# A one-column clear on GpSimd behind each indirect transfer of a vision tower with routed experts

### What does this kernel compute?

```python
router_probs = jax.nn.softmax(router_logits, axis=-1)        # 64 experts
topk_p, topk_i = jax.lax.top_k(router_probs, K)              # K = 6
topk_p = topk_p / (jnp.sum(topk_p, axis=-1, keepdims=True) + 1e-09)
...
expert_in = jnp.zeros((E, C + 1, D), x.dtype).at[se, safe_slot].set(x_flat[st])
...
hg = jnp.einsum('ecd,efd->ecf', expert_in, w_gate)
hu = jnp.einsum('ecd,efd->ecf', expert_in, w_up)
expert_out = jnp.einsum('ecf,edf->ecd', jax.nn.silu(hg) * hu, w_down)
...
sparse = jax.ops.segment_sum(fg[:, None] * expert_out.reshape(-1, D), dst, num_segments=N + 1)[:N]
return shared_out + sparse.reshape(B, S, D)
```

### What was edited?

A tile `pause` of 128 partitions and 24 columns is added. Behind each indirect transfer in `scatter` and in `spread`, GpSimd writes zeros to one column of it; nothing reads the tile. The last clear of a group raises the semaphore `paused`, and the next group waits for it before its transfers. The transfers and all the rest are unchanged.

```diff
+    pause = sb("pause", [128, TG * TOPK])
...
-... "idxy_r", "yo_r",
+... "idxy_r", "yo_r", "paused",
...
                 p.wait_ge(n["row_r"], g + 1)
                 p.wait_ge(n["goal_r"], g + 1)
                 p.wait_ge(n["idx_r"], g + 1)
+                after(p, n["paused"], g)
                 p.nop(nofuse=True)
                 for j in range(nj):
                     for k in range(TOPK):
                         p.indirect_dma_start(
                             xed[:, :], bass.IndirectOffsetOnAxis(ap=idxs[:, slot, j, k:k + 1], axis=0),
                             xr[:, slot, j, :], None).then_inc(scat[slot], 16)
+                        gap = p.memset(pause[:, TOPK * j + k:TOPK * j + k + 1], 0.0)
+                gap.then_inc(n["paused"], 1)
 
             def spread(q, slot, rnd):
                 p.wait_ge(n["idxy_r"], q + 1)
                 p.wait_ge(n["yo_r"], q + 1)
+                p.wait_ge(n["paused"], GR + q)
                 p.nop(nofuse=True)
                 for j in range(TG):
                     p.indirect_dma_start(
                         ytk[:, :], bass.IndirectOffsetOnAxis(ap=idxy[:, slot, j:j + 1], axis=0),
                         yo[:, slot % ES, j, :], None)\
                         .then_inc(yo_out[slot % ES], 16)
+                    gap = p.memset(pause[:, j:j + 1], 0.0)
+                gap.then_inc(n["paused"], 1)
```

More of the change, by code:

```diff
@@ L1037, in back @@
                  "early_v", "early_p", "late_v", "late_p", "tab_ready", "tail_z",
-                 "xet_done", "xeT_r", "geu_done", "the_r", "ae_r", "hh_r", "ht_done", "hT_r", "dn_done", "match_r", "found_r", "gi_r", "idxy_r", "yo_r",
+                 "xet_done", "xeT_r", "geu_done", "the_r", "ae_r", "hh_r", "ht_done", "hT_r", "dn_done", "match_r", "found_r", "gi_r", "idxy_r", "yo_r", "paused",
                  "h4k_in", "add1_r", "add2_r", "add3_r", "ot_r"):
```

### What does the profiler show before the change?

How to read it: one execution, slowest core, us unless ns; L and a number is a source line. 1 busy time by engine, 2 the same in 40 slices (tenths; PEclk the granted TensorE clock), 3 DMA queues, 4 the chain that set the end, 5 groups by cost and what they waited for, 6 DMA issues and landing times. The chain is left out here.

```text
span 3460.1 us, 62954 instructions
## 1 busy us (share of the span) xinstructions
PE 2557.4 (74%) x14076; PEld 1894.9 (55%) x14077; DVE 2183.4 (63%) x7761; ACT 1571.9 (45%) x4283; POOL 2436.6 (70%) x2518
## 2 busy tenths in 40 slices
PE   5999995777776777777677467877878777877772
PEld 4877773444443444444344246766667666766661
DVE  5999997567666766676676544444444444577773
ACT  5988885444444444344344223333333333333331
POOL 5777771067777777777777777777777777777774
PEclk8999997565566655565666578788897988787875
DMA  8888781122323323323223244444444444799984
GB/s 303 273 272 271 263 269 69 33 87 93 104 91 99 95 90 98 95 91 101 90 92 102 79 121 132 127 126 115 111 112 111 112 112 112 233 303 305 306 280 163
DMA packets 401886, 522.43 MB, mean 151 GB/s; under 512 B 65596, under 2 KB 329490, under 8 KB 390514
## 3 DMA queue, kind: packets, MB, share of 16 engines
q1 hardware_dynamic: 318546, 373.60, 36.1%
q0 software_dynamic: 83232, 147.75, 12.3%
HBM read 257.02 MB, written 264.08 MB: 151 GB/s over the span
## 5 line engine op out<-in xcount | busy, mean ns | idle before, releaser
L1098 POOL DMA_INDIRECT xed<-xr,idxs x1014 | 1001.5, 988 | 438.4 <-issue 302.6
L1107 POOL DMA_INDIRECT ytk<-yo,idxy x1080 | 1054.5, 976 | 332.1 <-issue 327.5
L1497 ACT ACTIVATE yo<-wide,gi 128x128 f32<-128x128 f32 x1080 | 308.7, 368 | 836.5 <-DMA ytk<-yo,idxy 778.2
L1357 PE MATMUL wide<-wdt,hT 64*128 x2160 | 375.2, 324 | 173.8 <-DVE hT L1848 171.9
L1839 DVE SCALAR_TENSOR_TENSOR ae<-the,bank 128x256 f32<-128x256 f32 x270 | 113.5, 420 | 585.0 <-ACT the L1488 583.4
L1339 PE MATMUL bank<-wgu,xeT 128*128 x2160 | 370.0, 325 | 129.4 <-ACT xeT L1482 127.0
L1357 PEld LDWEIGHTS wide<-wdt,hT 64*128 64x128 f32 x2160 | 316.1, 222 | 224.7 <-issue 221.4
L1339 PEld LDWEIGHTS bank<-wgu,xeT 128*128 128x128 f32 x2160 | 329.5, 233 | 173.0 <-issue 171.8
L1272 PE MATMUL wide<-xn,e 128*128 128x128 f32 (+3 forms) x1024 | 250.8, 365 | 43.3 <-ACT e L1425 43.3
L594 POOL TENSOR_TENSOR weff<-w,gam 128x384 f32<-128x384 f32 x338 | 269.0, 830 | 10.0 <-DMA tokb<-in_tokb 8.8
L1261 PE MATMUL bank<-xnT 128*128 128x169 f32 (+1 forms) x512 | 203.3, 525 | 41.9 <-ACT xnT L1415 41.9
(11 more groups left out here) (334 smaller groups left out, 4996.5 us busy)
## 6 DMA issues: line engine op xcount, KB each, us to landing
xin<-xed SPq DMA_DIRECT2D x1080, 74.0 KB
ytk<-zeros SPq DMA_DIRECT2D x42, 1536.0 KB, 9.7
yg<-ytk SPq DMA_DIRECT2D x42, 1536.0 KB, 7.7
xs<-in_xcol SPq DMA_DIRECT2D x42, 1280.0 KB, 6.7
ytk<-yo,idxy POOLq DMA_INDIRECT x1080
xed<-xr,idxs POOLq DMA_INDIRECT x1014, 2.4
H<-in_ximg SPq DMA_DIRECT2D x4, 2704.0 KB, 21.9
h1d<-H SPq DMA_DIRECT2D x42, 256.0 KB, 9.5
```

Of the source, the lines that this page charges most:

```text
L1098: p.indirect_dma_start(xed[:, :], bass.IndirectOffsetOnAxis(ap=idxs[:, slot, j, k:k + 1], axis=0), xr[:, slot, j, :], None).then_inc(scat[ ...
L1107: p.indirect_dma_start(ytk[:, :], bass.IndirectOffsetOnAxis(ap=idxy[:, slot, j:j + 1], axis=0), yo[:, slot % ES, j, :], None)\
L1357: last = pe.matmul(eO[slot % 2][:, j * D:(j + 1) * D], hT[:, slot % 2, j, :], wdt[:, bass.ds(e, 1), :].rearrange("p o f -> p (o f)"), star ...
L1497: last = a.activation(yo[:, slot % ES, j, :], eO[slot % 2][:, j * D:(j + 1) * D], ACT.Copy, scale=gi[:, slot, j, 0:1])
```

### How fast was the old version?

| | |
|---|---|
| time, median of 3 runs | 3471.8 us (3471.33 to 3472.52) |
| profiled execution, its own time | 3461.95 us |
| its span in the trace | 3460.1 us |
| TensorE busy | 2557.4 us (74%) |
| GpSimd busy | 2436.6 us (70%) |
| VectorE busy | 2183.4 us (63%) |
| ScalarE busy | 1571.9 us (45%) |
| mean granted TensorE clock | 0.744 |

### Faster or slower?

Change in run time: +5.2%.

The changed kernel takes 3650.99 us, the kernel before 3471.57 us in the runs beside it: 179 us more, ratio 1.0518 with a 95% interval from 1.0505 to 1.0532. The forecast was 3572 us, slower with a chance of 0.60, range 3330 to 3780. (One execution of the changed kernel took 10235 us for a reason that no trace shows; the ratio leaves it out, and without it the median is 3649.8 us.)

A forecast was written before the change was run, and what follows sets the result against it. The prediction took GpSimd's pace to bound the middle and expert stages. It added 126 us of clears to 3471.8 us, took off 27 us of slack, about 100 us more, and forecast 3572 us, range 3330 to 3780 us.

The forecast's parts named there:

- the middle and expert stages run at GpSimd's pace: Middle and expert stages: transfers follow one another at 1.27 us, so time added to one comes out at the end almost whole.
- the idle time ahead of the transfers as nearly all "issue": Scatters and spreads: GpSimd's idle time before them, 0.30 us per transfer, was taken as nearly all "issue".
- the clears add 0.035 to 0.09 us each, 126 us in all: Behind scatters and spreads: 2094 clears cost 73 to 188 us; 0.06 us each was taken, 126 us.
- all of the clear vanishes, 3472 us: Between transfers: each clear disappears wholly in the 0.30 us idle gap, time stays at 3472 us; chance of the same 0.13.
- the wait "should add little": Start of each group: waiting for the previous group's last clear adds little, as it ends before the sequencer comes round.
- The slack of 27 us in the middle stage: Middle stage, between groups: GpSimd's waits for VectorE, less the stage's start, leave 27 us to subtract from the clears' 126 us.
- The road to a faster kernel: Between transfers: a clear ends sooner what a transfer owes the one ahead, 0.10 us less each, about 3265 us; faster 0.27.

### Why the forecast had the side right and the causes exchanged

**The main cause.** The changed kernel is slower by 179 us because GpSimd, which paces the expert stage, now waits at the start of each group of four transfers for its own clear just issued. That costs 0.59 us for each of 270 groups of spreads, 159 us; in the traces, whose spans are 188.4 us apart, ten stalls that add 1.77 us each and a first spread that starts 12.8 us later are the rest within 2 us. It is shown from both sides: with all 2094 clears and a wait that asks for the clears of one group earlier, the kernel took 3463.57 us beside 3465.8 us of the kernel before; with a single clear a group and the fresh wait it took 3648.53 us; a second fresh wait in each group of spreads, with the number of clears as it was, brought it to 3802.63 us in a single run.

**That the middle and expert stages run at GpSimd's pace: right for the expert stage, in the main for the middle one.** The spreads follow one another at 1.27 us without a break, and the loss of the expert stage appeared whole at the end: 176.0 us more between the first and the last spread, 188.4 us more in the traces' spans. The forecast read the idle time ahead of the transfers as nearly all "issue". That holds for the spreads (327.5 of 332.1 us); ahead of the scatters it is 302.6 of 438.4 us, and nearly all the rest is a wait for VectorE.

**That the clears add 0.035 to 0.09 us each, 126 us in all: wrong, they add nothing.** The forecast took its bounds from clears in a row at the start of the kernel, and set these on top of the 1.27 us from one transfer to the next. But a transfer is preceded by 0.30 us in which GpSimd is idle, and part of this can be filled: the clear of 0.11 us left 0.19 us idle, and the distance stayed at 1.27. The forecast had named this case (all of the clear vanishes, 3472 us) and found that no row spoke for it. A clear of 128 x 512 behind each spread (0.54 us) showed the limit of it: 0.40 us more for each transfer, so about 0.13 us of the 0.30 are free.

**That the wait "should add little": wrong, and this is the step that hid the cause.** The argument was that the clear ends before GpSimd's sequencer, which takes up the instructions and passes the waits ahead of the engine, has come round. It is the other way about: the sequencer comes round far ahead of the clear. In the kernel before, its wait for `idxy` and `yo` at the start of a group (L1105, events of GpSimd's queue between 2600 and 2606 us; min, median and max in ns, then first and last start) was this:

```profile
L1105 POOLq EVENT_SEMAPHORE  x2: 2445/2445/2445, 2599.5 to 2604.6; - x2
```

The first began at 2599.5 and was over at 2601.95, and the first transfer of that group started at 2604.80: the sequencer stood 2.85 us ahead of the engine, with transfers in store, that is, handed over but not begun: two of the group before were still to start (2602.26 and 2603.53). The wait of the changed kernel for its clear (L1110, between 2700 and 2706 us) was passed only here:

```profile
L1110 POOLq EVENT_SEMAPHORE  x1: 17/17/17, 2701.6 to 2701.6; - x1
```

This is the end of the clear (2701.49 + 0.12 = 2701.61), and the group's first transfer started at 2702.39, 0.78 us later. A wait for one's own last instruction can't be passed before that instruction has ended, so it empties the store, and the way from the end of the clear to a started transfer lies bare: 0.78 us, of which 0.19 were there anyway. In the kernel that asks for the clears of one group earlier, the same wait was passed here:

```profile
L1110 POOLq EVENT_SEMAPHORE  x1: 17/17/17, 2702.5 to 2702.5; - x1
```

That too is right behind a group's last clear (2702.32 + 0.11 = 2702.43). By the count that it asks for it belongs to the next group, whose first transfer started at 2707.67: the sequencer passed it 5.2 us ahead, with a whole group in store, and nothing lies bare. The Trainium skill (GPSIMD Engine Reference, Instruction dispatch) says that completion gates what waits on an instruction's semaphore and does not hold back the next Pool instruction. The traces agree: 0.19 us from the clear's end to the transfer without a fresh wait, 0.78 with one; and clears in a row at the start of the kernel start 0.03 us apart at 0.09 us each, so the next one does not wait for the last.

**This price stood in the trace of before.** Where GpSimd had really waited for VectorE in the middle stage, the path is bare too. VectorE's last write, the wait and the transfer (first line: timeline of VectorE; second: events of GpSimd's queue at L1095; third: timeline of GpSimd):

```profile
1333.86 0.17 DVE L1680 SCALAR_TENSOR_TENSOR xr<-e,rden 128x24 f32<-128x24 f32 x1
...
L1095 POOLq EVENT_SEMAPHORE  x1: 43/43/43, 1334.1 to 1334.1; - x1
...
1334.85 1.04 POOL L1098 DMA_INDIRECT xed<-xr,idxs  x1 [3.59 <-DVE xr L1680]
```

From the end of the write at 1334.03 to the transfer at 1334.85 it took 0.82 us. From this one row a wait for the clear of the same engine would have been estimated at 0.82 us less the 0.19 to 0.30 us that are idle anyway, 0.52 to 0.63 us: times 270, 140 to 170 us for the spreads alone.

**The slack of 27 us in the middle stage: taken off the wrong term.** The forecast took 27 us of VectorE's waits off the price of the clears, which cost nothing; what fell into the stage was the fresh waits. From the last scatter of a group to the first of the next the kernel before took 1.26 to 1.30 us at 30 of its 42 borders (added up from the timelines); with fresh waits, in all three kernels that have them, no border took less than 1.96 us, some 0.70 us more. Borders at which GpSimd waited for VectorE anyway hid part of it: the 42 borders together grew from 75.5 to 93.6 us, 18 us. How much of the 12.8 us by which the first spread came later is the change stays open: from the first to the last scatter the changed kernel took 1345.1 us and the one before 1331.8, but the kernel with wide clears behind the spreads, whose scatters are those of before, took 1339.5.

**The sum.** 100 us were forecast and 179 measured. A term of 126 us that is nought and a term of about 160 us that was set to nought gave a total on the right side. That the time came out slower and inside the range of 3330 to 3780 us is luck: the two errors offset each other.

**The road to a faster kernel did not open.** The forecast gave 0.27 to a faster kernel, its strongest way there being that a clear ends sooner something that a transfer owes to the transfer ahead of it (3265 us). A transfer owes nothing to the transfer right ahead of it that a clear could end sooner: the distance with a clear between was 1.26 to 1.27 us, within 0.01 of that without.

### What carries over to other kernels?

A wait on a semaphore that the engine's own latest instruction raises lays bare the way from the sequencer to the engine, every time (0.59 us a group here). Ask for the value of one round earlier and give the buffer a second set, and it costs nothing (3463.57 us here, against 3650.99). Before pricing an added instruction, look at the idle gap it will stand in, and before pricing an added wait, look at how far ahead of the engine the sequencer passes its waits; the price of a late wait can be read wherever the trace has an engine that was really released by another. On GpSimd take distances from start to start: the Trainium skill (Perfetto Trace Analysis, GPSIMD Engine Instruction) says to treat a GpSimd instruction's span in a profile as unreliable and to time by the spacing of the starts. Here the clears added 261 us of busy time and no time from start to start.

### What did the runs show of the hardware?

- The 0.30 us between two indirect transfers of GpSimd have two parts: 0.17 to 0.19 us stay idle ahead of a transfer behind a clear of 0.11 as of 0.54 us, and the other 0.11 to 0.13 us can be filled with a clear for nothing.
- From the end of the clear that was waited for to the start of an indirect transfer took 0.78 us on an empty queue, and 0.82 us from the end of VectorE's write. With transfers in store it is hidden: the sequencer passed its waits 2.85 us ahead, and 5.2 us in the kernel with the older wait.
- With fresh waits GpSimd stood 1.96 us at "issue" ten times, always between the first and the second transfer of a group, and always 26 groups apart (148.6 us at first):

```profile
2210.48 0.11 POOL L1116 MEMSET pause<- 128x1 f32 x1
2212.55 0.96 POOL L1112 DMA_INDIRECT ytk<-yo,idxy  x1 [1.96 <-issue]
```

  They come at the same ten transfers, 104 apart, in the kernel with one clear a group and in the one with two waits too, though their groups have different numbers of instructions (1.96 us idle behind a clear, 2.05 behind a transfer). So they go by the number of transfers and not by instructions or time. In the kernel before, with the older wait and with the wide clears these transfers show no such gap. Together they are 10 x 1.77 = 18 us. That a filled store hides them fits this, but was not tried, and what happens in them stays open.
- TensorE's granted clock followed GpSimd's pace, though no edit touched TensorE. Between 2100 and 2900 us it was 0.85 with spreads 1.27 us apart (0.86 with the older wait), 0.72 in the changed kernel (1.43 us apart on average), 0.59 with two waits (1.57) and 0.50, the lower of its two levels, with wide clears (1.67).
